# Neighbourhood attention plus a two-of-eight expert layer on one core: biases moved into the normalised row

## The chip, the cores and the metric

The kernel runs on one core of a Trainium2 chip. The metric is the device time of one execution in microseconds; a shown time is the median of several runs. TensorE is called PE, VectorE DVE, ScalarE ACT, GpSimd POOL and SyncE SP below, as in the profile.

## The reference, cut to what matters

There are 16 x 512 = 8192 tokens of width 128, all float32.

```
xn  = (x - mean(x)) / sqrt(var(x) + 1e-5)                 # per token, no gain and no offset
q,k,v = xn @ w_q + b_q, xn @ w_k + b_k, xn @ w_v + b_v    # 16 heads of 8
attn  = softmax over a window of 7 neighbours (3 before, 3 after, same sequence)
out1  = attn(v) @ w_o + b_o
logits = xn @ Wg.T + bg                                   # 8 experts
out2  = sum over the 2 best experts of gate * 2 * gelu(xn @ W1[e].T) @ W2[e].T   # rank 64 each
result = x + out1 + out2
```

The sum of a normalised row is zero, since its mean has been taken off. So `xn @ W` equals `xn @ (W - 1 w_last)`, where `w_last` is the last row of `W`, and the last row of that difference is zero.

## The kernel before, in words

Each of the 128 partitions holds 64 tokens in a row, so that most neighbours of a token are in slots of the same partition; three tokens on either side (the halo, 6 per partition) are loaded and projected beside them. The 64 slots are worked in eight groups of eight (`GROUPS`, `GROUP`), and each engine has its order of work written out by hand; they are tied by semaphores alone.

The projections are done in float32r with two-part splits, three matmuls for each product: high by low, low by high, high by high. `project(n, b)` on PE does the eight slots of group n. For each slot `project_position` first issues a bias matmul (L936: a stationary tile of ones, `ones_r`, against `bias_r`, 264 wide for k, q and gate logits; v gets no bias here) and then three matmuls 392 wide (L939) into one of three PSUM banks; ACT copies the bank out in `group_in` (L519, L521, L525). The bias of v goes through the output: one small matmul computes `b_v @ w_o` (L1108) in the preamble, and DVE adds it to `b_o` (L890 to L894). `experts_out` starts its PSUM bank with another bias matmul (L997: `ones_r` against the 128-wide output row read four times over). The halo has its own `project_halo` with the same `project_position`, 256 wide and 128 wide for the bias.

The loop body of PE for step t is: the rest of the attention output of t-1, score transposes of t, `gates_T(t+1)`, `project(t+2)`, `experts_out(t)`, `hidden(t+1)`, half of the attention output of t, `transposes(t+3)`. So `project(3)` to `project(7)` are in the bodies of steps 1 to 5, and `project(2)` in that of step 0, while `project(0)`, `project(1)` and `project_halo` are in the preamble.

The gates of a group go through DRAM: SP writes `gT` to `gates_dram` (L298) and reads it back spread over 64 partitions per expert (L307, four DMAs of 512 KB); POOL multiplies `hid` with them (`gated`, L424) before `experts_out`.

In the preamble ACT issues the loads of constants and weights, one behind another on its queue: `const_sb` (L458), `wp_raw` (L459), `b_proj` (L460), `b_o` (L461), `b_v` (L463), `w1_raw` (L464), `w_out` (L465), `w2_sb` (L466). SP issues group 0 of `X` (L279), the halo rows in four DMAs (L283 and L286, of 15 and 112 rows, and of 112 and 15 rows), and then the other seven groups of `X` one after another, each issued when the one before has landed (L289). DVE's preamble is, in program order: statistics of group 0 (L665), statistics of the halo (L865), `split` of the projection weights into high and low part (L859, L860), three bias operations (L871 to L873), `early_normalise(0)` (L675), statistics of group 1, `low_part(0)` (L683), `split` of `w1`, and so on. PE warms up on 48 transposes of the constant tile (L1100), then does `transposes(0)` (L922), waits for `s_prep` at `PREP_PROJ` and does `project(0)`.

Of the kernel before, what the change touches and what calls it, by code (L numbers as in the profile page):

```python
# [53 lines left out]
B_PROJ = W_ALL - DIM  # L54
B_ALL = B_PROJ + DIM
# [32 lines left out]
def attention_and_experts(nc, x, w_proj, b_proj, bv, wo, bo, w1, w2, const, out):  # L88
# [6 lines left out]
    with ExitStack() as ctx:  # L95
# [20 lines left out]
        bias_r = sb("bias_r", [P, B_ALL], f32r)  # L116
# [56 lines left out]
        bias_raw = early(0, 64, B_ALL)  # L173
        bias_hi = early(0, 64, B_ALL).bitcast(f32r)
        bv_col = early(0, P, 1)
        bv_rep = early(0, P, 64)
# [35 lines left out]
        s_zero = sem("s_zero")  # L212
        s_prep = sem("s_prep")
        s_bvo = sem("s_bvo")
# [241 lines left out]
        def _(act):  # L456
# [3 lines left out]
            act.dma_start(bias_raw[:, 0:B_PROJ], b_proj).then_inc(s_bias, 16)  # L460
            act.dma_start(bias_raw[:, B_PROJ:], bo.rearrange("(a n) -> a n", a=1).broadcast_to([64, DIM]))\  # L461
                .then_inc(s_bias, 16)
            act.dma_start(bv_col, bv.rearrange("(p a) -> p a", a=1)).then_inc(s_bias, 16)  # L463
            act.dma_start(w1_raw, w1).then_inc(s_w1, 16)  # L464
            act.dma_start(w_out[:], wo).then_inc(s_w2in, 16)  # L465
            act.dma_start(w2_sb[:], w2.rearrange("(c p) n -> p c n", p=P)).then_inc(s_w2in, 16)  # L466

            def normalise(n):

                rstd, shift = group_rows[3:]  # L470
                act.wait_ge(s_norm, n + 1)
                act.wait_ge(s_xT, 2 * n)
                for j in range(GROUP):
                    last = act.activation(xn[:, j, :], X[:, bass.ds(n * GROUP + j, 1), :], ACT.Identity,
                                          bias=shift[:, j:j + 1], scale=rstd[:, j:j + 1])
                last.then_inc(s_xn, 1)

            def normalise_halo():
                rstd, shift = halo_rows[3:]
                act.wait_ge(s_halo_norm, 1)  # L480
                for j in range(HALO):
                    last = act.activation(halo_xn[:, j, :], XH[:, j, :], ACT.Identity,
# [60 lines left out]
            def q_in(t, h):  # L543
# [4 lines left out]
                elif h == 0:  # L548
                    act.wait_ge(s_halo_kv_sb, HALO)
                else:  # L550
                    act.wait_ge(s_prep, PREP_BV_IN)
# [102 lines left out]
        def _(dve):  # L654
            nc.vector.memset(bias_r[:].bitcast(f32), 0.0).then_inc(s_zero, 1)
            nc.vector.memset(gates[:], 0.0).then_inc(s_zero, 1)
            nc.vector.memset(ones_r[:].bitcast(f32), 1.0).then_inc(s_zero, 1)

# [9 lines left out]
            def early_normalise(n):  # L668
# [5 lines left out]
                for j in range(GROUP):  # L674
                    last = nc.vector.tensor_scalar(xn[:, j, :], X[:, n * GROUP + j, :], rstd[:, j:j + 1],  # L675
# [180 lines left out]
            def split(hi, lo, raw, arrived, count):  # L856

                dve.wait_ge(arrived, count)
                prepared(nc.vector.tensor_copy(hi, raw), wait=True)  # L859
# [4 lines left out]
            for j in range(HALO):  # L864
                last = nc.vector.bn_stats(halo_rows[0][:, j, :], XH[:, j, :])  # L865
            last.then_inc(s_halo_stat, 1)
            split(wp_hi[:], wp_lo[:], wp_raw, s_wp, 16)
            dve.wait_ge(s_bias, 16 * 3)
            dve.wait_ge(s_zero, 3)
            proj = slice(0, B_PROJ)  # L870
            prepared(nc.vector.tensor_copy(bias_hi[:, proj], bias_raw[:, proj]), wait=True)  # L871
            prepared(nc.vector.tensor_copy(bias_r[0:1, proj], bias_hi[0:1, proj].bitcast(f32)))
            prepared(nc.vector.tensor_tensor(bias_r[32:33, proj], bias_raw[32:33, proj],  # L873
                                             bias_hi[32:33, proj].bitcast(f32), ALU.subtract))
# [4 lines left out]
            prepared(nc.vector.tensor_copy(bv_rep, spread(bv_col, [0, 64])))  # L879
            assert prep[0] == PREP_BV  # L880
            split(w1_hi[:], w1_lo[:], w1_raw, s_w1, 16)
# [11 lines left out]
            prepared(nc.vector.tensor_copy(bias_r[0:1, full], bias_hi[0:1, full].bitcast(f32)))  # L893
            prepared(nc.vector.tensor_tensor(bias_r[32:33, full], bias_raw[32:33, full],  # L894
                                             bias_hi[32:33, full].bitcast(f32), ALU.subtract))
# [16 lines left out]
        def _(pe):  # L912
# [195 lines left out]
            nc.tensor.matmul(qbank[1][0:64, 0:DIM], bv_rep, w_out[:], start=True, stop=True)\  # L1108
                .then_inc(s_bvo, 1)
# [54 lines left out]
```

## Time and profile before

| | |
|---|---|
| median of 3 runs | 294.89 us (294.69 to 295.21) |
| the profiled execution's own time | 293.56 us |
| its span, first to last instruction | 291.8 us |
| mean granted TensorE clock | 0.988 of full speed |
| PE, DVE, POOL, ACT busy | 93%, 88%, 72%, 60% of the span |

The span is what the rows below are counted in, from its start. The profiled execution took 1.76 us more than its span, and 1.33 us less than the median of the runs shown. In a row of the trace, a clock of 1.00 is 2.4 GHz and one of 0.50 is 1.2 GHz.

### The profile page before, as it was taken

Reading aid. Unit: us, or ns where it says so; the run is one execution under the profiler, and the core shown is the slowest. Engines: PE = TensorE matmul, PEld = TensorE weight load, DVE = VectorE, ACT = ScalarE, POOL = GpSimd, SP = SyncE. Lnnn points to the kernel's source line nnn. Section 1 sums busy time; section 2 is a strip of 40 time slices with the busy share of each in tenths; the row PEclk is TensorE's granted clock in tenths of the full one; section 3 lists DMA queues with packets and bytes.
Section 4 is the critical chain, followed back from the end, with each engine's and each line's share of the span. In section 5 each row is a group of like instructions: output and inputs, shape, how many; then the busy total and the mean of one; then the engine's idle time right before and its main releaser. Section 6 shows DMA issues by size and latency. Waiting matters only on the chain.

```text
span 291.8 us, 5357 instructions
## 1 busy us (share of the span) xinstructions
PE 270.4 (93%) x1992; PEld 253.8 (87%) x1992; DVE 255.9 (88%) x341; ACT 175.6 (60%) x431; POOL 211.3 (72%) x246
## 2 busy tenths in 40 slices
PE   2979888997879999999999999999999999999985
PEld 2877678986769989998899889998999899999975
DVE  3867699989997999998899989997999789999993
ACT  1088973993629854894749763985576463844300
POOL 2864427889699999779995999566877689739510
PEclk9979999999999999999999999999999999999979
DMA  6644229001910590158002940257015600590102
GB/s 197 210 136 136 93 73 216 5 0 47 218 32 1 166 201 0 51 147 171 0 1 81 200 88 0 79 124 163 3 73 150 145 2 0 133 224 12 72 0 75
DMA packets 13542, 27.18 MB, mean 93 GB/s; under 512 B 1230, under 2 KB 3020, under 8 KB 13516
## 3 DMA queue, kind: packets, MB, share of 16 engines
q1 hardware_dynamic: 12108, 25.82, 35.1%
q10 hardware_dynamic: 1408, 1.01, 1.2%
q8 instruction: 16, 0.26, 0.4%
q14 instruction: 10, 0.08, 0.1%
HBM read 22.37 MB, written 4.46 MB: 92 GB/s over the span
## 4 chain that ended last, share of the span: by engine, by line
PE 70%; DMA 10%; DVE 9%; POOL 4%; ACT 3%; issue 2%; SPq 1%; POOLq 0%; ACTq 0%
PE ybank L1002 16%; PE chain L1056 15%; PE front L1024 10%; PE front L939 7%; DMA spread_gates<-gates_dram 7%; PE chain L980 6%; PE ybank L1064 4%; PE chain L1024 3%; POOL hid L424 3%; PE chain L939 3%; PE front L922 2%; DMA prod<-in_x_dram 2%; PE front L936 2%; DVE prod L748 1%; DVE qbank L757 1%
## 5 line engine op out<-in xcount | busy, mean ns | idle before, releaser
L424 POOL TENSOR_TENSOR hid<-hid,spread_gates 128x512 f32<-128x512 f32 x64 | 84.7, 1356 | 18.2 <-DMA spread_gates<-gates_dram 15.5
L748 DVE TENSOR_TENSOR prod<-qbank,KV 128x3584 f32<-128x3584 f32 x16 | 62.2, 3889 | 10.0 <-PE chain L1056 7.6
L802 DVE TENSOR_TENSOR prod<-sc,KV 128x3584 f32<-128x3584 f32 (+1 forms) x22 | 63.9, 2929 | 1.6 <-POOL sc L413 1.6
L1002 PEld LDWEIGHTS ybank<-w_sb,hid 128*128 128x128 f32 x512 | 59.7, 192 | 0.7
L1002 PE MATMUL ybank<-w_sb,hid 128*128 128x128 f32 x512 | 59.7, 275 | 0.0
L1056 PE MATMUL chain<-const_sb,prod 128*128 128x128 f32 x448 | 53.3, 278 | 4.2 <-DVE prod L802 4.2
L1056 PEld LDWEIGHTS chain<-const_sb,prod 128*128 128x128 f32 x448 | 51.1, 144 | 6.2 <-DVE prod L802 2.2
L413 POOL TENSOR_TENSOR sc<-sc,srec 128x448 f32<-128x448 f32 x16 | 26.9, 1686 | 17.5 <-DVE srec L794 17.5
L535 ACT ACTIVATE hid<-front 128x512 f32<-128x512 f32 x48 | 28.5, 598 | 11.7 <-PE front L1024 8.1
L567 ACT ACTIVATE oT_sb<-chain 128x512 f32<-128x512 f32 x16 | 9.6, 598 | 40.4 <-PE chain L1056 40.4
L757 DVE TENSOR_REDUCE qbank<-prod 128x448 f32<-128x3584 f32 x8 | 31.1, 3894 | 0.2
L339 POOL TENSOR_TENSOR group_mean<-group_st 128x8 f32<-128x8 f32 x8 | 16.0, 2006 | 19.4 <-DVE group_st L665 19.3
L980 PE MATMUL chain<-const_sb,prod 128*112 128x128 f32 x256 | 29.3, 273 | 0.0
L980 PEld LDWEIGHTS chain<-const_sb,prod 128*112 128x112 f32 x256 | 28.5, 174 | 0.0
L519 ACT ACTIVATE KV<-front 128x256 f32<-128x256 f32 x48 | 19.7, 410 | 6.7 <-PE front L939 5.7
L1024 PE MATMUL front<-x_hi,w_lo 128*128 128x512 f32 x48 | 20.2, 421 | 0.1
L559 ACT ACTIVATE sc<-qbank 128x448 f32<-128x448 f32 x16 | 16.5, 1034 | 5.2 <-DVE qbank L782 5.1
L1024 PE MATMUL front<-x_hi,w_hi 128*128 128x512 f32 x48 | 19.0, 395 | 0.0
L1024 PE MATMUL front<-x_lo,w_hi 128*128 128x512 f32 x48 | 18.9, 394 | 0.0
L577 ACT ACTIVATE scT<-chain 112x512 f32<-112x512 f32 x8 | 4.8, 598 | 23.2 <-PE chain L980 23.2
L339 POOL TENSOR_TENSOR group_rstd<-group_rstd,const_sb 128x8 f32<-128x8 f32 x24 | 16.8, 699 | 1.9
L380 POOL TENSOR_TENSOR X<-X,oT_sb 128x512 f32<-128x512 f32 x14 | 17.7, 1288 | 0.0
(148 smaller groups left out, 569.4 us busy)
## 6 DMA issues: line engine op xcount, KB each, us to landing
spread_gates<-gates_dram SPq DMA_DIRECT2D x32, 512.0 KB, 8.6
X<-in_x_dram SPq DMA_DIRECT2D x8, 512.0 KB, 3.6
out_dram<-X SPq DMA_DIRECT2D x7, 512.0 KB, 2.8
out_dram<-X SPq DMA_DIRECT2D x2, 256.0 KB, 2.1
prod<-in_x_dram SPq DMA_DIRECT2D x2, 168.0 KB, 4.6
prod<-in_w_dram ACTq DMA_DIRECT2D x1, 256.0 KB, 5.5
w_sb<-in_w_dram ACTq DMA_DIRECT2D x1, 256.0 KB, 6.1
gates_dram<-gT SPq DMA_DIRECT2D x8, 32.0 KB, 2.5
```

The source lines that it names most:

```text
L339: nc.gpsimd.tensor_tensor(out, in0, in1, alu).then_inc(done, 1)
L413: nc.gpsimd.tensor_tensor(sc[h][:], sc[h][:], spread(srec[h][:, 0:1], [1, HW], [0, WINDOW]), ALU.mult).then_inc(s_prob, 1)
L424: nc.gpsimd.tensor_tensor(hid[:, i, :], hid[:, i, :], spread_gates[:, m, h * HD:(h + 1) * HD], ALU.mult).then_inc(s_hidg, 1)
L535: act.activation(hid[:, i, :], rounds[i % 3][:], ACT.Gelu).then_inc(s_hid, 1)
L748: nc.vector.tensor_tensor(spread(prod[h][:, 0, 0:1], [DIM, WINDOW], [WINDOW * DIM, HALF], [1, DIM]), spread(qbank[h][:, 0:1], [0, WINDOW], ...
L757: nc.vector.tensor_reduce(qbank[1][:, 0:HALF * WH], spread(prod[1][:, 0, 0:1], [HEAD_DIM, HALF * WH], [1, HEAD_DIM]), AX, ALU.add).then_in ...
L802: last = nc.vector.tensor_tensor(spread(prod[h][:, 0, first * DIM:first * DIM + 1], [HD, WINDOW], [HEAD_DIM, pairs], [1, HEAD_DIM]), sprea ...
L939: last = nc.tensor.matmul(bank[:, 0:width], a, b[:, 0:width], start=False, stop=i == 2, skip_group_check=True)
L980: last = nc.tensor.matmul(chain[0][0:WH, j * P:(j + 1) * P], p, ident, is_transpose=True, start=d == 0, stop=d == HEAD_DIM - 1)
L1002: last = nc.tensor.matmul(ybank[h][:, j * DIM:(j + 1) * DIM], hid[:, h * CHUNKS + m, j * P:(j + 1) * P], w2_sb[:, m, :], start=False, stop ...
L1024: last = nc.tensor.matmul(rounds[i % 3][:], a[:, m * P:(m + 1) * P], c[:, h * HALF:(h + 1) * HALF, :], start=a is w1_lo, stop=a is w1_hi a ...
L1056: last = nc.tensor.matmul(chain[h][:, j * P:(j + 1) * P], prod[h][:, k, j * DIM:(j + 1) * DIM], ident, is_transpose=True, start=k == 0, st ...
```

## The change

The last row of each projection weight and of `w1` is subtracted from all the others on DVE; the last row of the weight tile then holds the bias (for `w1`: zero), and the last element of each normalised row is a constant 1, set once, with the normalisation writing 127 elements. Both bias matmuls of the projection, the `b_v @ w_o` matmul and what hangs on it are gone. The subtrahend `w_last` is a tile of 128 partitions by 904 elements (392 for the projections, 512 for `w1`): rows 0 to 126 are one DRAM row read 127 times, row 127 is zero. The output bias row is loaded 512 wide instead of 128.

```diff
-B_PROJ = W_ALL - DIM
-B_ALL = B_PROJ + DIM
+FREE = DIM - 1
...
-        bias_r = sb("bias_r", [P, B_ALL], f32r)
+        bias_r = sb("bias_r", [P, HD], f32r)
...
+        w_last = early(0, P, W_ALL + CHUNKS * P)
+        bias_raw = early(0, 64, HD)
+        bias_hi = early(1, 64, HD).bitcast(f32r)
...
             act.dma_start(wp_raw, w_proj).then_inc(s_wp, 16)
-            act.dma_start(bias_raw[:, 0:B_PROJ], b_proj).then_inc(s_bias, 16)
-            act.dma_start(bias_raw[:, B_PROJ:], bo.rearrange("(a n) -> a n", a=1).broadcast_to([64, DIM]))\
-                .then_inc(s_bias, 16)
-            act.dma_start(bv_col, bv.rearrange("(p a) -> p a", a=1)).then_inc(s_bias, 16)
+            act.dma_start(w_last[0:FREE, :], w_end[0:1, :].broadcast_to([FREE, W_ALL + CHUNKS * P]))\
+                .then_inc(s_wp, 16)
+            act.dma_start(w_last[FREE:P, :], w_end[1:2, :]).then_inc(s_wp, 16)
             act.dma_start(w1_raw, w1).then_inc(s_w1, 16)
+            act.dma_start(bias_raw, bass.AP(bo.tensor, 0, [[0, 64], [0, HALF], [1, DIM]])).then_inc(s_bias, 16)
...
-                    last = act.activation(xn[:, j, :], X[:, bass.ds(n * GROUP + j, 1), :], ACT.Identity,
+                    last = act.activation(xn[:, j, 0:FREE], X[:, bass.ds(n * GROUP + j, 1), 0:FREE], ACT.Identity,
...
-                else:
-                    act.wait_ge(s_prep, PREP_BV_IN)
...
+            nc.vector.memset(xn[:, :, FREE:DIM], 1.0).then_inc(s_one, 1)
+            nc.vector.memset(halo_xn[:, :, FREE:DIM], 1.0).then_inc(s_one, 1)
...
-            def split(hi, lo, raw, arrived, count):
+            def split(hi, lo, raw, end, arrived, count):
 
                 dve.wait_ge(arrived, count)
+                prepared(nc.vector.tensor_tensor(raw, raw, end, ALU.subtract), wait=True)
                 prepared(nc.vector.tensor_copy(hi, raw), wait=True)
                 prepared(nc.vector.tensor_tensor(lo, raw, hi.bitcast(f32), ALU.subtract))
...
-            split(wp_hi[:], wp_lo[:], wp_raw, s_wp, 16)
-            dve.wait_ge(s_bias, 16 * 3)
-            dve.wait_ge(s_zero, 3)
-            proj = slice(0, B_PROJ)
-            prepared(nc.vector.tensor_copy(bias_hi[:, proj], bias_raw[:, proj]), wait=True)
-            prepared(nc.vector.tensor_copy(bias_r[0:1, proj], bias_hi[0:1, proj].bitcast(f32)))
-            prepared(nc.vector.tensor_tensor(bias_r[32:33, proj], bias_raw[32:33, proj],
-                                             bias_hi[32:33, proj].bitcast(f32), ALU.subtract))
+            split(wp_hi[:], wp_lo[:], wp_raw, w_last[:, 0:W_ALL], s_wp, 16 * 3)
...
-            prepared(nc.vector.tensor_copy(bv_rep, spread(bv_col, [0, 64])))
-            assert prep[0] == PREP_BV
-            split(w1_hi[:], w1_lo[:], w1_raw, s_w1, 16)
+            split(w1_hi[:], w1_lo[:], w1_raw, w_last[:, W_ALL:], s_w1, 16)
...
-            dve.wait_ge(s_bvo, 1)
-            full = slice(B_PROJ, B_ALL)
-            prepared(nc.vector.tensor_tensor(bias_raw[:, full], qbank[1][0:64, 0:DIM], bias_raw[:, full],
-                                             ALU.add), wait=True)
-            prepared(nc.vector.tensor_copy(bias_hi[:, full], bias_raw[:, full]), wait=True)
...
+            dve.wait_ge(s_bias, 16)
+            dve.wait_ge(s_zero, 3)
+            prepared(nc.vector.tensor_copy(bias_hi, bias_raw), wait=True)
...
             def project_position(bank, hi, lo, width):
-
-                nc.tensor.matmul(bank[:, DIM:width], ones_r[:], bias_r[:, 0:width - DIM],
-                                 start=True, stop=False, skip_group_check=True)
                 for i, (a, b) in enumerate(((hi, wp_lo), (lo, wp_hi), (hi, wp_hi))):
-                    last = nc.tensor.matmul(bank[:, 0:width], a, b[:, 0:width], start=False,
-                                            stop=i == 2, skip_group_check=True)
+                    last = nc.tensor.matmul(bank[:, 0:width], a, b[:, 0:width], start=i == 0, stop=i == 2)
...
-                nc.tensor.matmul(ybank[h][:], ones_r[:],
-                                 spread(bias_r[:, B_PROJ:B_PROJ + 1], [0, HALF], [1, DIM]),
-                                 start=True, stop=False, skip_group_check=True)
+                nc.tensor.matmul(ybank[h][:], ones_r[:], bias_r[:], start=True, stop=False, skip_group_check=True)
...
+            pe.wait_ge(s_one, 2)
             transposes(0)
...
-            nc.tensor.matmul(qbank[1][0:64, 0:DIM], bv_rep, w_out[:], start=True, stop=True)\
-                .then_inc(s_bvo, 1)
...
+    w_proj = _np.concatenate([a["L0_attn_w_v"], a["L0_attn_w_k"], a["L0_attn_w_q"], a["L0_ffn_Wg"].T], axis=1)
+    b_proj = _np.concatenate([a["L0_attn_b_v"], a["L0_attn_b_k"], a["L0_attn_b_q"], a["L0_ffn_bg"]])[None]
+    w1 = a["L0_ffn_W1"].reshape(EXPERTS * RANK, DIM).T
+    w_end = _np.concatenate([w_proj[FREE:], w1[FREE:]], axis=1)
...
+        "w_proj": _np.concatenate([w_proj[:FREE], b_proj]),
+        "w1": _np.concatenate([w1[:FREE], _np.zeros_like(w1[FREE:])]),
+        "w_end": _np.concatenate([w_end, _np.zeros_like(w_end)]),
```

## Rows read from the trace of the kernel before

**Rows 1.** The page, section 4: shares of the chain that ended last.
```profile
PE 70%; DMA 10%; DVE 9%; POOL 4%; ACT 3%; issue 2%; SPq 1%; POOLq 0%; ACTq 0%
```

**Rows 2.** Windows: start:end, length, engines busy (instructions), PE clock, DMA share, GB/s.
```profile
60.00:78.00 18.00, 15.45 (x109) 13.38 (x108) 16.79 (x27) 11.85 (x22) 14.68 (x19) 1.00 0.32 80
155.80:187.50 31.70, 31.62 (x241) 29.89 (x240) 29.32 (x36) 22.14 (x56) 27.29 (x29) 1.00 0.36 86
```

**Rows 3.** The chain in order of time: start, length (us), what.
```profile
8.34 1.26 DVE halo_st L865 x6
...
41.30 12.37 DMA spread_gates<-gates_dram
...
86.65 0.33 PE chain L1037
...
263.49 3.90 DVE prod L748
```

**Rows 4.** Timeline of PE in `project(6)`: start, length, line, out<-in.
```profile
182.56 0.28 PE L936 MATMUL front<-bias_r,ones_r 128*128 128x264 f32 x1
182.68 0.34 PE L939 MATMUL front<-wp_lo,x_hi 128*128 128x392 f32 x1
...
183.22 0.28 PE L936 MATMUL chain<-bias_r,ones_r 128*128 128x264 f32 x1
```

**Rows 5.** Timeline of PE in `project(0)`: bias matmuls of its second and third slot.
```profile
17.54 0.42 PE L936 MATMUL front<-bias_r,ones_r 128*128 128x264 f32 x1
18.74 0.42 PE L936 MATMUL chain<-bias_r,ones_r 128*128 128x264 f32 x1
```

**Rows 6.** Timeline of ACT behind the exponentials of one step, same columns.
```profile
187.97 0.48 ACT L519 ACTIVATE KV<-front 128x256 f32<-128x256 f32 x1
...
188.50 0.46 ACT L519 ACTIVATE KV<-front 128x256 f32<-128x256 f32 x1
```

**Rows 7.** Timeline of DVE in one step; in brackets idle before, and its releaser.
```profile
170.52 3.89 DVE L748 TENSOR_TENSOR prod<-qbank,KV 128x3584 f32<-128x3584 f32 x1 [0.67 <-PE chain L1056]
...
176.31 3.89 DVE L748 TENSOR_TENSOR prod<-qbank,KV 128x3584 f32<-128x3584 f32 x1 [0.43 <-PE chain L1056]
```

**Rows 8.** Timeline of the preamble, DVE and the ACT queue.
```profile
1.68 0.53 ACTq L460 DMA_DIRECT2D prod<-in_b_proj_dram  x1
...
9.51 0.35 DVE L859 CAST wp_hi<-prod 128x392 fp32r<-128x392 f32 x1
9.89 0.57 DVE L860 TENSOR_TENSOR wp_lo<-prod,wp_hi 128x392 fp32r<-128x392 f32 x1
10.38 0.28 DVE L871 CAST prod<-prod 64x264 fp32r<-64x264 f32 x1
...
11.52 2.14 DVE L675 TENSOR_SCALAR xn<-X,group_rstd,group_shift 128x128 f32<-128x128 f32 x8
...
20.10 2.14 DVE L675 TENSOR_SCALAR xn<-X,group_rstd,group_shift 128x128 f32<-128x128 f32 x8 [2.53 <-POOL group_shift L370]
```

**Rows 9.** The page, section 3: DMA queue, packets, MB, share of 16 engines' span.
```profile
q1 hardware_dynamic: 12108, 25.82, 35.1%
```

**Rows 10.** DMA issues, a pair of halo loads and a load of `X`: KB each, us to landing.
```profile
prod<-in_x_dram SPq DMA_DIRECT2D x2, 22.5 KB, 4.8
...
X<-in_x_dram SPq DMA_DIRECT2D x8, 512.0 KB, 3.6
```

**Rows 11.** Windows with columns as in rows 2: `X` and weights; `X` alone; the gates' spread.
```profile
3.50:4.00 0.50, 0.00 (x0) 0.00 (x0) 0.00 (x0) 0.00 (x0) 0.00 (x0) 1.00 1.02 394
...
21.00:22.00 1.00, 1.00 (x8) 1.00 (x8) 1.00 (x5) 0.95 (x5) 0.00 (x0) 1.00 0.93 381
...
45.00:47.00 2.00, 2.00 (x21) 2.00 (x20) 2.00 (x4) 0.57 (x1) 0.70 (x2) 1.00 1.02 237
```

**Rows 12.** Timeline of DVE at the end of its preamble, same columns as rows 7.
```profile
30.19 0.33 DVE L894 TENSOR_TENSOR bias_r<-prod 1x128 fp32r<-1x128 f32 x1
32.66 3.89 DVE L748 TENSOR_TENSOR prod<-qbank,KV 128x3584 f32<-128x3584 f32 x1 [2.15 <-ACT qbank L552]
```

More of the change, by code:

```diff
@@ L85, in projected, with attention_and_experts @@
     return n * GROUP + j + 1
-def attention_and_experts(nc, x, w_proj, b_proj, bv, wo, bo, w1, w2, const, out):
+def attention_and_experts(nc, x, w_proj, w1, w_end, wo, bo, w2, const, out):
     f32, f32r = mybir.dt.float32, mybir.dt.float32r
@@ L172, in attention_and_experts @@
         w1_raw = early(0, P, CHUNKS * P)
[L173 to L176, printed above, removed]
+        w_last = early(0, P, W_ALL + CHUNKS * P)
+        bias_raw = early(0, 64, HD)
+        bias_hi = early(1, 64, HD).bitcast(f32r)
         halo_xn = early(1, P, HALO, DIM)
@@ L212, in attention_and_experts @@
         s_zero = sem("s_zero")
+        s_one = sem("s_one")
         s_prep = sem("s_prep")
-        s_bvo = sem("s_bvo")
         s_stat = sem("s_stat")
@@ L481, in normalise_halo @@
                 for j in range(HALO):
-                    last = act.activation(halo_xn[:, j, :], XH[:, j, :], ACT.Identity,
+                    last = act.activation(halo_xn[:, j, 0:FREE], XH[:, j, 0:FREE], ACT.Identity,
                                           bias=shift[:, j:j + 1], scale=rstd[:, j:j + 1])
@@ L674, in early_normalise @@
                 for j in range(GROUP):
-                    last = nc.vector.tensor_scalar(xn[:, j, :], X[:, n * GROUP + j, :], rstd[:, j:j + 1],
+                    last = nc.vector.tensor_scalar(xn[:, j, 0:FREE], X[:, n * GROUP + j, 0:FREE], rstd[:, j:j + 1],
                                                    shift[:, j:j + 1], ALU.mult, ALU.add)
@@ L886, in _ @@
             choose(0)
-            dve.wait_ge(s_bvo, 1)
-            full = slice(B_PROJ, B_ALL)
-            prepared(nc.vector.tensor_tensor(bias_raw[:, full], qbank[1][0:64, 0:DIM], bias_raw[:, full],
-                                             ALU.add), wait=True)
-            prepared(nc.vector.tensor_copy(bias_hi[:, full], bias_raw[:, full]), wait=True)
-            prepared(nc.vector.tensor_copy(bias_r[0:1, full], bias_hi[0:1, full].bitcast(f32)))
-            prepared(nc.vector.tensor_tensor(bias_r[32:33, full], bias_raw[32:33, full],
-                                             bias_hi[32:33, full].bitcast(f32), ALU.subtract))
+            dve.wait_ge(s_bias, 16)
+            dve.wait_ge(s_zero, 3)
+            prepared(nc.vector.tensor_copy(bias_hi, bias_raw), wait=True)
+            prepared(nc.vector.tensor_copy(bias_r[0:1, :], bias_hi[0:1, :].bitcast(f32)))
+            prepared(nc.vector.tensor_tensor(bias_r[32:33, :], bias_raw[32:33, :],
+                                             bias_hi[32:33, :].bitcast(f32), ALU.subtract))
             assert prep[0] == PREP_ALL
@@ L1129 @@
 LAST_PARTS = 4
-PREP_PROJ, PREP_BV, PREP_W1, PREP_BV_IN, PREP_ALL = 5, 6, 8, 9, 12
+PREP_PROJ, PREP_W1, PREP_ALL = 3, 6, 9
 def kernel(**inputs):
@@ L1141 @@
     a = {k: _np.asarray(v) for k, v in inputs.items()}
-    b_proj = _np.zeros((64, B_PROJ), _np.float32)
-    b_proj[0::32] = _np.concatenate([a["L0_attn_b_k"], a["L0_attn_b_q"], a["L0_ffn_bg"]])
+    w_proj = _np.concatenate([a["L0_attn_w_v"], a["L0_attn_w_k"], a["L0_attn_w_q"], a["L0_ffn_Wg"].T], axis=1)
+    b_proj = _np.concatenate([a["L0_attn_b_v"], a["L0_attn_b_k"], a["L0_attn_b_q"], a["L0_ffn_bg"]])[None]
+    w1 = a["L0_ffn_W1"].reshape(EXPERTS * RANK, DIM).T
+    w_end = _np.concatenate([w_proj[FREE:], w1[FREE:]], axis=1)
     arrays = {
         "x": a["L0_attn_hidden_states"],
-        "w_proj": _np.concatenate([a["L0_attn_w_v"], a["L0_attn_w_k"], a["L0_attn_w_q"],
-                                   a["L0_ffn_Wg"].T], axis=1),
-        "b_proj": b_proj,
-        "b_v": a["L0_attn_b_v"],
+        "w_proj": _np.concatenate([w_proj[:FREE], b_proj]),
+        "w1": _np.concatenate([w1[:FREE], _np.zeros_like(w1[FREE:])]),
+        "w_end": _np.concatenate([w_end, _np.zeros_like(w_end)]),
         "w_o": a["L0_attn_w_o"],
         "b_o": a["L0_attn_b_o"],
-        "w1": a["L0_ffn_W1"].reshape(EXPERTS * RANK, DIM).T,
         "w2": a["L0_ffn_W2"].transpose(0, 2, 1).reshape(EXPERTS * RANK, DIM),
```

## The prediction

> **What bounds the kernel now.** I read the chain of waits first. PE holds 70% of it, DMA 10% and DVE 9% [rows 1]. In order of time the chain begins in DVE's preamble behind the halo load, waits 12.37 us for the gates' spread at 41.30, comes back to PE at 86.65 and stays there for five rounds of the loop, until DVE takes over at 263.49 for the last products [rows 3]. Then the windows: in a round of 31.70 us PE is busy for 31.62, DVE for 29.32 and POOL for 27.29, while between 60 and 78 us PE is busy for 15.45 of 18.00 and DVE for 16.79 [rows 2]. So there are three stretches: a preamble to about 32 us in which DVE, the loads, ACT and PE hand work to one another, a stretch to 86.65 that DVE and the way of the gates through DRAM bound, and a stretch in which each PE microsecond is a microsecond of the kernel. The last timelines to read are PE in one `project`, DVE in a round, and DVE and the DMA queues in the first 12 us.
>
> **The gain on PE in the bound stretch.** A slot of `project` goes from one bias matmul at 182.56 to the next at 183.22, 0.66 us, and the first of the three wide matmuls starts 0.12 us behind the bias matmul [rows 4]. Starts are the measure and not the 0.28 us of one matmul, since matmuls overlap. `project(3)` to `project(7)` lie behind 86.65: 5 x 8 slots x 0.12 = 4.8 us. `project(2)`, and `project(1)` at 38 us, are under the cover of DVE and of the 12.37 us wait [rows 3]: nothing for those.
>
> Is something else late next? ACT empties a slot's bank in 0.53 us when it has a backlog (187.97 to 188.50 [rows 6]); a slot of PE will take 0.54, so ACT just keeps up, and exponentials in between fall behind as now, with three banks and `experts_out` between. DVE in a round waits 0.67 and 0.43 us for PE, 1.10 together [rows 7]; a round gets 0.96 shorter. So DVE has about 0.1 us left and PE still sets the round, by little. If both slack figures deceive, the whole 4.8 may be lost; that is the upper bound of this item, and its lower bound is the full 4.8. I take 4.8.
>
> **The gain in the preamble.** In `project(0)` a slot takes 1.20 us (17.54 to 18.74) [rows 5], against 0.66 at full clock [rows 4]: three of its slots ran at the lower level of 1.2 GHz after PE's pause behind the warm-up. A bias matmul there costs twice 0.12. So three slots at 0.24 and five at 0.12, 1.3 us. PE's pause will be longer now (below), and one slot more at the low clock would cost about 0.4. I take 1.0 of the bounds 0.8 and 1.3. Two halo slots on the chain give 2 x 0.1 = 0.2.
>
> **The DVE operations.** Before `early_normalise(0)`, the three bias operations went from 10.38 to 11.52 (1.14 us), and one subtraction 392 wide comes in, as long as that of L860, 0.57 [rows 8]. From the arrival of the weights to the first normalisation it will be 0.57 + 0.38 + 0.6 = 1.6 us (the 0.38 is 9.51 to 9.89), where it was 2.0. The subtraction for `w1`, 512 wide, costs 0.57 x 512/392 = 0.74; DVE idles 2.53 us behind it, ahead of the next normalisation [rows 8], so it is hidden. At the end of the preamble four operations of 128 columns become three of 512: up to 0.5 us more, hidden by 2.15 us of idle time [rows 12]. Without either cover they would cost 1.2 together. The memsets of the ones run while DVE has nothing. A normalised row of 127 in place of 128 and the bias matmul of `experts_out` (512 columns both ways) I put at nothing, with 0.5 us either way. The wait of `q_in` for DVE goes, but its engine stands behind the halo copies there: nothing.
>
> **The new load, and where it lands.** `w_last` is needed by the first `split`, and DVE has its program order: behind that wait stand the normalisation and statistics of every early group, so POOL, ACT and PE wait too. The load writes 127 partitions x 904 x 4 B = 459 KB, from one DRAM row read 127 times. What matters is over how many DMA engines it is dealt. The trace tells something: SP's queue has 12108 packets [rows 9]. The code's loads and stores on it are 61 DMAs with 11134 data rows (8 x 128 and 2 x (15 + 112) for `x`, 8 x 64 and 32 x 256 for the gates, 9 x 128 for the output). The other 974 are 59 x 16 + 2 x 15: one closing packet per engine used, with 15 engines in each of the two halo DMAs of 15 rows, and 16 in those of 112 and 128. Each is an equal deal: 8, 7 or 1 rows for each engine. 127 has no equal deal over 2 to 16 engines, and the kernel before loads its 127 halo rows as 112 and 15. I take it that this DMA goes to a single engine. The page "DMA: Bandwidth & Descriptors" of the Trainium skill has the rule in its section "Why a DMA increments its semaphore by 16 and not by 1": a DMA issued from SP or ACT uses the largest number up to 16 that divides the slowest dimension, and 127 rows all go to one; the counts above agree with it, though no DMA of 127 rows is in this trace.
>
> The rate of one engine: `X` alone moves at 381 GB/s with a share of 0.93, so 381 / (16 x 0.93) = 25.6 GB/s for an engine; `X` with the weights 394 / 16 = 24.6; the gates' spread, which also reads one DRAM row for many partitions, 237 / 16 = 14.8 [rows 11]. I take 24, near `X`, since in the spread all 16 engines read the same row at once, and here one does. The same engine has SP's loads beside it: its sixteenth of group 0 (33 KB) and the halo (12 KB), and of the later groups of `X`. Such a group lands in 3.6 us [rows 10]; with its 33 KB in turn with `w_last` it is about 5, so five of them fit before the end, 164 KB. In all 459 + 33 + 12 + 164 = 668 KB at 24 GB/s, 27.8 us. Its DMA takes the place in the queue that had its issue at 1.68 [rows 8]; data runs from about 3, and closing takes some 1 us: it lands at 32. The bounds: with 459 KB alone at 25.6 GB/s (17.9 us) it lands at 22; with the spread's rate (31.0 us) and seven groups (274 KB, 10.7 us) at 46. The Trainium skill's table of specifications on that page gives an engine about 27 GiB/s; by that figure the 668 KB would take 23 us, and the sum would be 5 us less.
>
> The first normalisation starts at 32 + 1.6 = 33.6 in place of 11.52 [rows 8]: 22.1 us later. None of this is hidden: PE has nothing but the transposes before `PREP_PROJ`, and what DVE, POOL and ACT do between 11.52 and 32 all needs that normalisation or stands behind it. Only POOL's halo chain and the `X` loads get done in the pause, and neither set the end there. The later loads of ACT's queue (`w1`, `w_out`, `w2`) have a share on the blocked engine too; `w1` is some 1 us behind `w_last` and wanted 6 us behind it.
>
> **The sum.** +22.1 - 4.8 - 1.0 - 0.2 = +16.1. The profiled execution took 293.56: 309.7. The median of the runs shown lies 1.33 above it, which I keep: 311.0.
>
> **The rivals.**
> *The load is spread over all engines (the side of faster).* If 127 rows are dealt unequally, the 459 KB and the wider bias row are 492 KB more at 394 GB/s, 1.25 us for the halo and all behind it; DVE saves 1.14 - 0.6; the sum is 0.7 - 6.0 = -5.3, or 289.6. For it: the rows of 15 and 112 do not exclude it. Against it: equal shares in all 61 DMAs, and the split of the halo. It decides as soon as `w_last` lands before about 16 us.
> *A slow single engine.* Reading one row over and over stays at 14.8 GB/s, and the load lands at 46: 14 us more, 325. For it: the gates' spread. Against: there every engine reads the same row.
> *The gain on PE is eaten up.* The single engine, and DVE or ACT sets the round as before: 311 + 4.8 = 315.8. For it: slack of 0.1 and 0.01 us. Against: DVE's waits for PE are 1.1 in every round.
>
> **How the numbers follow.** The forecast has 0.68, the slow engine 0.13, the eaten gain 0.05, the spread load 0.14 (0.02 of that with its gain gone, so within 0.2%). About 0.2% is what a measurement of this kernel can tell from no change. Slower is then 0.86, the same 0.02, faster 0.12. The likeliest case has 302 to 321 for itself (landing at 22 to 42); with a part of the slow engine I give 301 to 322, and leave out the spread load and the slowest end.
>
> **What would show it.** The gap of PE between the warm-up and `transposes(0)` grows by some 22 us; DVE waits for `w_last` ahead of the first `split`; DMA share in that stretch is near one sixteenth (0.06) between the `X` loads, some 25 GB/s; from the first normalisation on all is as before, with 0.54 us for a slot and rounds of 30.7. If DVE's first `split` begins before 12 us, the landing step is wrong; if rounds stay at 31.7, the step on PE is. A landing at another time with a share of one sixteenth means that only the rate was off.

## The result: 310.14 us, 5% slower, and the profile after

| | before | after |
|---|---|---|
| median of 4 runs | 295.05 us (294.69 to 295.92) | 310.14 us (308.74 to 310.77) |
| profiled execution, its span | 293.56, 291.8 | 308.74, 306.9 |
| mean granted clock | 0.988 | 0.95 |

The ratio is 1.050, with a 95% interval from 1.0455 to 1.0545. The forecast was 311.0 us. Medians and ratios in this document leave out an execution that took over 1.5% longer than the fastest of its kernel, which happened once, in E4. The kernel before was measured again beside each group of experiments, so what an experiment is held against differs a little (293.95 to 294.79 us). The chain that ended last, from the page of the changed kernel (shares, as in [rows 1]):

```profile
PE 66%; DMA 15%; DVE 7%; POOL 5%; ACT 3%; issue 2%; ACTq 0%; SPq 0%; POOLq 0%
```

And the same chain in order of time (start, length, what), to hold against [rows 3]:

```profile
2.25 27.70 DMA prod<-in_w_end_dram
...
31.45 2.14 DVE xn L673 x8
...
58.41 1.83 DMA gates_dram<-gT
...
106.41 0.33 PE chain L1019
106.74 1.08 PE front L924 x6
...
137.53 1.08 PE front L924 x6
...
278.80 3.91 DVE prod L746
```

The first link alone is 27.70 us of a load. The chain hangs it on the single row of the same tile, issued behind the 127 rows at 2.25; that issue holds ACT's queue until 13.54, 16 us before the tile is complete. The two loads of the tile are one event here. The rounds of the loop are 30.79 us apart (106.74, 137.53). DVE and the ACT queue in the preamble (start, length, engine, line, operation; in brackets the idle time before and its releaser):

```profile
29.96 0.57 DVE L857 TENSOR_TENSOR prod<-prod 128x392 f32<-128x392 f32 x1 [18.17 <-DMA prod<-in_w_end_dram]
...
1.68 0.54 ACTq L458 DMA_DIRECT2D prod<-in_w_end_dram  x1
2.25 11.29 ACTq L460 DMA_DIRECT2D prod<-in_w_end_dram  x1
13.57 0.36 ACTq L461 DMA_DIRECT2D prod<-in_w_dram  x1
```

DVE stands still for 18.17 us ahead of the first subtraction. In this stretch the windows (columns as in [rows 2]) show one busy DMA engine of sixteen (a share of 0.06 to 0.07, 23 to 29 GB/s) whenever the other fifteen are done with their parts of a group of `X`. The clock is still at 1.00 at 12 us, while PE works on its warm-up, and at 0.50 from 18 us on, PE having stood still since 13.3:

```profile
12.00:13.00 1.00, 1.00 (x11) 1.00 (x10) 0.00 (x0) 0.00 (x0) 0.81 (x5) 1.00 0.06 26
...
25.00:26.00 1.00, 0.00 (x0) 0.00 (x0) 0.00 (x0) 0.00 (x0) 0.00 (x0) 0.50 0.07 27
...
137.50:168.30 30.80, 30.71 (x233) 28.95 (x232) 29.27 (x36) 21.89 (x56) 27.76 (x30) 1.00 0.35 88
```

The last row is a round: PE is busy for 30.71 of 30.80 us, so it still sets the loop. Where the 15.1 us of span come from, each stretch read from the two chains:

| stretch | before | after | difference | forecast |
|---|---|---|---|---|
| start to first normalisation | 11.52 | 31.45 | +19.9 | +22.1 |
| from there to the first gates written | 25.93 | 26.96 | +1.0 | -1.2 |
| to the gates' transpose ahead of `project(3)` | 49.20 | 48.00 | -1.2 | 0 |
| to DVE's last products | 176.84 | 172.39 | -4.45 | -4.8 |
| to the end | 28.31 | 28.10 | -0.2 | 0 |

Four questions went to the chip: whether the single engine is the cause, or the repeated row, or the bytes; whether PE's gain is there by itself; why the second row has the wrong sign; and what the load does to other loads.

### The profile page after: what moved, and what is told of

The parts are those of the page before. It is cut to its first block, busy times and chain, and to the rows that moved or that the text cites. A ratio compares the mean times of both kernels' runs of the same rounds, so it can differ in the third digit from the quotient of the medians.

```text
span 306.9 us, 5213 instructions
## 1 busy us (share of the span) xinstructions
PE 265.7 (87%) x1920; PEld 247.6 (81%) x1920; DVE 256.4 (84%) x340; ACT 173.2 (56%) x431; POOL 212.2 (69%) x246
## 3 DMA queue, kind: packets, MB, share of 16 engines
q10 hardware_dynamic: 1506, 1.50, 1.8%
## 4 chain that ended last, share of the span: by engine, by line
PE 66%; DMA 15%; DVE 7%; POOL 5%; ACT 3%; issue 2%; ACTq 0%; SPq 0%; POOLq 0%
PE ybank L984 15%; PE chain L1038 14%; PE front L1006 10%; DMA prod<-in_w_end_dram 9%; PE front L924 6%; PE chain L964 6%; DMA spread_gates<-gates_dram 5%; POOL hid L422 4%; PE chain L1006 4%; PE ybank L1046 4%; PE front L910 3%; PE chain L924 2%; DVE prod L746 1%; DVE qbank L755 1%; DMA gates_dram<-gT 1%
## 5 line engine op out<-in xcount | busy, mean ns | idle before, releaser
L1038 PE MATMUL chain<-const_sb,prod 128*128 128x128 f32 x448 | 54.4, 278 | 4.3 <-DVE prod L800 4.2
L411 POOL TENSOR_TENSOR sc<-sc,srec 128x448 f32<-128x448 f32 x16 | 26.9, 1689 | 13.3 <-DVE srec L792 13.3
L910 PE MATMUL front<-const_sb,xn 128*128 128x128 f32 x64 | 10.6, 300 | 21.2 <-DVE xn L673 20.4
L910 PEld LDWEIGHTS front<-const_sb,xn 128*128 128x128 f32 x64 | 7.4, 151 | 25.5 <-issue 24.1
L924 PE MATMUL front<-wp_lo,x_hi 128*128 128x392 f32 x48 | 17.7, 369 | 2.8 <-DVE x_lo L681 2.8
```

The lines of the kernel that those rows point to most:

```text
L411: nc.gpsimd.tensor_tensor(sc[h][:], sc[h][:], spread(srec[h][:, 0:1], [1, HW], [0, WINDOW]), ALU.mult).then_inc(s_prob, 1)
L910: last = nc.tensor.transpose(front[h][:, j * P:(j + 1) * P], xn[:, h * HALF + j, :], ident)
L1038: last = nc.tensor.matmul(chain[h][:, j * P:(j + 1) * P], prod[h][:, k, j * DIM:(j + 1) * DIM], ident, is_transpose=True, start=k == 0, st ...
```

## Experiments on the load

**E1, 112 and 15 rows.** The same bytes into the same tile, by two DMAs whose row counts can be dealt out equally.

```diff
-            act.dma_start(w_last[0:FREE, :], w_end[0:1, :].broadcast_to([FREE, W_ALL + CHUNKS * P]))\
-                .then_inc(s_wp, 16)
+            for a, b in ((0, P - 16), (P - 16, FREE)):
+                act.dma_start(w_last[a:b, :], w_end[0:1, :].broadcast_to([b - a, W_ALL + CHUNKS * P]))\
+                    .then_inc(s_wp, 16)
```

> The kernel after, with the 127 repeated rows of the last weight row loaded as 112 + 15 rows instead of in one DMA; the same bytes from the same DRAM row. Theory S (one DMA of 127 rows is dealt to a single engine, because 127 has no equal deal): the load lands before 10 us, DVE's first split starts at 10 to 12 us instead of 29.96, and the time is 289 to 292 us. Theory R (what is slow is reading one DRAM row 127 times, however it is dealt): first split after 20 us, time above 300 us.

Measured: 289.60 us against 294.66, ratio 0.9825 (0.9765 to 0.9884). DVE's first operation on the weights starts without a wait for a load:

```profile
10.87 0.55 DVE L858 TENSOR_TENSOR prod<-prod 128x392 f32<-128x392 f32 x1
```

So 20 us of the changed kernel are the row count of one DMA. With the load dealt out, the change is a gain of 1.75%.

**E2 and E3, 127 and 128 different rows.** The row is now stored 127 times in DRAM, followed by the row of zeros. E2 loads 127 of these rows in one DMA, E3 all 128.

```diff
+            act.dma_start(w_last[0:FREE, :], w_end[0:FREE, :]).then_inc(s_wp, 16)    # E2
+            act.dma_start(w_last[FREE:P, :], w_end[FREE:P, :]).then_inc(s_wp, 16)    # E2
+            act.dma_start(w_last, w_end).then_inc(s_wp, 16)                          # E3
```

> The kernel after, but the subtrahend comes from 127 separate rows in DRAM (copies of the same values), still in one DMA of 127 rows. Theory S: nothing changes, first split at 28 to 32 us, time 308 to 311 us. Theory R: the load is fast, first split at 10 to 12 us, time 289 to 292 us.

> As the run with 127 separate rows, but the zero row comes in the same DMA, so that it has 128 rows. Theory S: 16 engines with 8 rows each, first split at 10 to 12 us, time 289 to 292 us, like the 112 + 15 run within 1 us. A theory that only the 459 KB count, by whatever engines: still near 310 us.

Measured: E2 309.67 us (one run); E3 290.04 against 294.66, ratio 0.9853 (0.9778 to 0.9927). DVE in E2 waits as in the changed kernel:

```profile
30.35 0.57 DVE L856 TENSOR_TENSOR prod<-prod 128x392 f32<-128x392 f32 x1 [18.27 <-DMA prod<-in_w_end_dram]
```

E3's page, its queue of ACT and the load:

```profile
q10 hardware_dynamic: 1520, 1.50, 1.9%
...
prod<-in_w_end_dram ACTq DMA_DIRECT2D x1, 452.0 KB, 6.8
```

One row more makes the load land after 6.8 us, though there are more bytes. Reading one row over and over costs nothing that can be seen: E2 has no repeated row and is as slow. The packet counts say the same by themselves. The changed kernel's page has this for the queue of ACT:

```profile
q10 hardware_dynamic: 1506, 1.50, 1.8%
```

Its loads write 1407 rows, the single row is one more, six of the DMAs use 16 engines (96 closing packets), and the single row closes with one. That is 1505; one closing packet is left for the 127 rows. E3 has 14 more: the 127 rows and the single row with a closing packet each (130) became 128 rows with sixteen (144).

**E6, no `X` beside it.** SP holds groups 1 to 7 of `X` until the three loads that `s_wp` counts have landed.

```diff
             with sp.Fori(1, GROUPS) as n:
+                sp.wait_ge(s_wp, 16 * 3)
```

> The kernel after, with the loads of groups 1 to 7 of X held back until the weights and the 127-row load have landed. It measures the rate of the single engine by itself. If the two queues share one engine's 24 GB/s, the load lands 5 groups x 33 KB / 24 GB/s = 5 to 7 us earlier, at 22 to 24 us. If its own rate is the limit (some 17 GB/s for rows of 3616 B), it lands at 29 to 30 us as now. The statistics of group 1 wait for the held load, so the time may not fall: 306 to 312 us.

Measured: 304.71 us (one run). DVE is released at 25.30, 4.7 us before the 29.96 of the changed kernel, and the stretch just ahead of it shows the load with nothing beside it (windows):

```profile
22.00:25.00 3.00, 0.00 (x0) 0.00 (x0) 0.00 (x0) 0.00 (x0) 0.00 (x0) 0.50 0.06 25
```

25 GB/s, near the 24 of the prediction. By this rate the 4.7 us are the part of the engine that groups of `X` had taken: at 24 GB/s that is 113 KB, or 3.4 groups of 33 KB.

**E8, two loads of 127 rows.** The 392 columns that the projections need go first, the 512 for `w1` follow; both stay at 127 rows.

```diff
+            act.dma_start(w_last[0:FREE, 0:W_ALL], w_end[0:1, 0:W_ALL].broadcast_to([FREE, W_ALL])).then_inc(s_wp, 16)
+            act.dma_start(w_last[FREE:P, 0:W_ALL], w_end[1:2, 0:W_ALL]).then_inc(s_wp, 16)
+            act.dma_start(w_last[0:FREE, W_ALL:], w_end[0:1, W_ALL:].broadcast_to([FREE, CHUNKS * P])).then_inc(s_w1, 16)
+            act.dma_start(w_last[FREE:P, W_ALL:], w_end[1:2, W_ALL:]).then_inc(s_w1, 16)
```

> The kernel after, with the 127-row load cut in two by columns: 392 columns for the projections first (199 KB), 512 columns for w1 behind (260 KB), each still 127 rows in one DMA. Theory S: the landing goes with the bytes on the single engine, first split at 13 to 16 us, the split of w1 waits until some 30 us, time 300 to 309 us. A theory that the single DMA has a long fixed cost: first split after 20 us.

Measured: 304.18 us (one run). The first wait of DVE ends at 18.00, later than the 13 to 16 that was expected, and a second wait comes in (timeline of DVE and of the ACT queue):

```profile
18.00 0.57 DVE L858 TENSOR_TENSOR prod<-prod 128x392 f32<-128x392 f32 x1 [8.02 <-DMA prod<-in_w_end_dram]
32.35 0.69 DVE L858 TENSOR_TENSOR prod<-prod 128x512 f32<-128x512 f32 x1 [4.75 <-DMA prod<-in_w_dram]
...
9.04 12.00 ACTq L461 DMA_DIRECT2D prod<-in_w_end_dram  x1
21.07 0.36 ACTq L462 DMA_DIRECT2D prod<-in_w_dram  x1
```

The issue behind the second load takes 12.00 us, so `w1` is issued only at 21.07. About 6 of the 20 us of E1 come back. Why the shorter rows came 2 us late is open; the second load, issued while the first was under way, may have taken a part of the engine, which no run separates.

**E7 and E12, the load alone.** The kernel before, with one more load of 127 rows of 904 elements into a tile that nothing reads. E7 puts it third in ACT's queue, E12 behind all others.

```diff
+            act.dma_start(unused[0:127, :], bass.AP(x.tensor, 0, [[0, 127], [1, 904]])).then_inc(s_unused, 16)
```

> The kernel before, with one more DMA of 127 rows of 904 elements at the same place in ACT's queue, into a tile that nothing reads; only the very end waits for it. It separates the waiting for this load from what the load takes from others. Theory W (the loss is the wait of DVE's first split): 295 to 298 us, the halo and weight loads some 1 to 3 us later through the shared engine. Theory C (contention on that engine and its queue is the loss): above 303 us. The weights queued behind it on ACT's queue have a share on the same engine, so w1 and the projection bias may well land only after 20 us, which would speak for C.

> The kernel before, with the 127-row load that nothing reads now behind all weight loads in ACT's queue instead of ahead of the biases. In the run with it ahead of them the time was 315.5 us though nothing waited for that load itself. Theory Q (what is lost is the queue behind such a load: the later loads' share on that one engine, and their issue): 294 to 297 us here. Theory C (sharing one engine with SP's X and halo loads is what costs): above 300 us.

Measured: E7 315.49 us against 294.66, ratio 1.0699 (1.0634 to 1.0765), slower than the changed kernel itself. E12 302.56 (one run). Both times theory C has it: W had 295 to 298 us for E7, Q had 294 to 297 for E12. E7's timeline:

```profile
2.25 11.41 ACTq L464 DMA_DIRECT2D prod<-in_b_proj_dram  x1
...
14.33 1.89 ACTq L467 DMA_DIRECT2D prod<-in_b_v_dram  x1
...
30.99 0.29 DVE L875 CAST prod<-prod 64x264 fp32r<-64x264 f32 x1 [18.41 <-DMA prod<-in_b_v_dram]
```

DVE waits for `b_v`, a load of 512 bytes in the same queue: first its issue is late, then it lands 16.64 us after that issue, when the unread load has gone. In E12 nothing stands behind the load in its queue, and the weights come in time. What suffers is SP. E12's chain:

```profile
5.13 7.29 DMA X<-in_x_dram
12.60 6.72 DMA X<-in_x_dram
...
26.43 6.80 DMA X<-in_x_dram
33.41 3.47 DMA X<-in_x_dram
...
40.74 0.34 SPq L291
41.29 3.15 DMA gates_dram<-gT
```

A group of `X` takes 6.7 to 7.3 us while the load runs and 3.5 when it is over ([rows 10] has 3.6). Each group goes over all 16 engines and lands with the slowest, and SP issues the groups one behind another, so it comes to the gates' write at 41.29, where the kernel before wrote them at 37.45. That is 3.8 of the 8 us. Another 2.9 are lost by the transposes ahead of `project(3)`, which start at 93.40 instead of 86.65: the two writes of gates on that way take 3.15 and 3.65 us, where they took 1.85 and 1.79. Behind these transposes PE runs at the lower clock for a while. Why the writes are slower is open.

## Experiments on PE

**E4, the bias matmuls gone and nothing else.** The kernel before without the bias matmul of `project_position`; the biases of k, q and the gates' logits are left out.

```diff
-                nc.tensor.matmul(bank[:, DIM:width], ones_r[:], bias_r[:, 0:width - DIM],
-                                 start=True, stop=False, skip_group_check=True)
```

> The kernel before without the bias matmul of each projected slot (the biases of k, q and the gate logits are left out of the computation); all else stays. It measures the gain on PE by itself. Theory P (each of the 40 slots behind the gates' wait gives 0.115 us, and nothing takes its place): rounds of 30.8 us, 1 us more from the preamble, time 288.5 to 290 us. Theory D (DVE or ACT sets the round next): rounds of 31.2 us or more, 291.5 us or above.

Measured: 287.68 us (285.70 to 289.08) against 293.95, ratio 0.9754 (0.9676 to 0.9832), more gain than the 288.5 to 290 of theory P. The rows below are from an execution of 291.14 us. Its later rounds are 30.67 us apart (chain):

```profile
120.58 1.06 PE front L937 x6
...
151.24 1.07 PE front L937 x6
...
181.91 1.08 PE front L937 x6
```

The gain on PE is real and whole in the loop, and neither DVE nor ACT takes it back. In this execution the round before these took longer, and its timeline shows why:

```profile
87.99 0.33 PE L1034 MATMUL chain<-const_sb,gates 128*128 128x128 f32 x1 [2.25 <-POOL gates L405]
...
88.70 0.34 PE L937 MATMUL front<-wp_lo,x_hi 128*128 128x392 f32 x1
88.88 0.34 PE L937 MATMUL front<-wp_hi,x_lo 128*128 128x392 f32 x1
...
89.52 0.53 PE L937 MATMUL chain<-wp_hi,x_lo 128*128 128x392 f32 x1
89.84 0.53 PE L937 MATMUL chain<-wp_hi,x_hi 128*128 128x392 f32 x1
```

1.5 us behind a wait of 2.25 us the same matmuls start 0.32 apart instead of 0.18. Something like it happens in the changed kernel at 50 us. Its PE timeline in the halo's part:

```profile
50.23 0.39 PE L924 MATMUL qbank<-wp_lo,spread_gates 128*128 128x256 f32 x1 [2.08 <-ACT KV L506]
...
51.28 0.40 PE L1006 MATMUL front<-x_lo,w_hi 128*128 128x512 f32 x1
51.51 0.53 PE L1006 MATMUL front<-x_hi,w_hi 128*128 128x512 f32 x1
51.84 0.63 PE L1006 MATMUL front<-x_hi,w_lo 128*128 128x512 f32 x1
52.27 0.63 PE L1006 MATMUL front<-x_lo,w_hi 128*128 128x512 f32 x1
```

The starts are 0.23 apart and then 0.43. The kernel before waits there too, for 1.47 us, and its clock stays at 1.00:

```profile
30.22 0.33 PE L936 MATMUL qbank<-bias_r,ones_r 128*128 128x128 f32 x1 [1.47 <-ACT KV L508]
```

But the longer wait does not bring the fall by itself. The profiled executions of E2, E3 and E6 have it too, with 2.09, 2.09 and 2.08 us, and keep 1.00 behind it. E3, timeline and windows:

```profile
30.95 0.39 PE L922 MATMUL qbank<-wp_lo,spread_gates 128*128 128x256 f32 x1 [2.09 <-ACT KV L504]
...
31.00:38.00 7.00, 6.07 (x30) 4.27 (x30) 5.24 (x4) 6.51 (x15) 2.76 (x4) 1.00 0.26 78
```

These three need 7.01 or 7.02 us from the fifth halo slot to the gates' write, the changed kernel 8.18 and E1 8.17. So the fall costs 1.16 us, and it came in five profiled executions (the changed kernel, E1, E5, E8, E11) and stayed away in three. The three that kept the clock there had paid in `project(0)`: five slots at the lower clock, where the changed kernel had four and E1 three. What decides between the two is not shown. In sum E1 and E3, where no load is late, need 25.70 and 25.61 us from the first normalisation to the gates' write, only 0.2 to 0.3 less than the 25.93 of the kernel before.

**E5 and E11, a longer warm-up.** If the long pause of PE ahead of `transposes(0)` explains the wrong sign (theory K), a warm-up that lasts until the weights are there must take it away. E5 has 172 transposes in place of 48, E11 has 232.

> The kernel after with 172 warm-up transposes in place of 48, so that PE works through the wait for the 127-row load. Theory K (the stretch from the first normalisation to the gates' write is 1.0 us longer than before, where 1.2 us less was forecast, because PE's clock is at 1.2 GHz after the long pause): that stretch falls from 26.96 to 24.5 to 25.5 us and the time to 307 to 309 us. Rival (the stretch is longer because ACT and POOL do their preamble work later in it): no change, 309.5 to 311 us.

> The kernel after with 232 warm-up transposes, to reach up to the first normalised rows at 33 us; in the run with 172 they ended at 26.7, the clock had fallen again by 32 us and nothing was gained. Theory K: transposes(0) run at 2.4 GHz, 0.9 us sooner, and the stretch from the first normalisation to the gates' write falls from 26.96 to 25.7 to 26.2 us. Rival: it stays at 26.8 or more.

Measured: E5 309.16 us against 293.95, ratio 1.0495 (1.0429 to 1.0562). Its warm-up ended at 26.73, and the clock was at 0.50 again by 32, so it says nothing for or against K. In E11 (310.96 us, one run) it lasted; its PE timeline, and that of the changed kernel behind it:

```profile
34.09 1.07 PE L910 MATMUL front<-const_sb,xn 128*128 128x128 f32 x8 [1.33 <-DVE xn L673]
```

```profile
33.72 1.94 PE L910 MATMUL front<-const_sb,xn 128*128 128x128 f32 x8 [20.44 <-DVE xn L673]
```

The stretch from the first normalisation to the gates' write is 25.79 us (31.81 to 57.60) against 26.96, so 1.17 us of it are the cold start: the transposes and one slot of `project(0)`. The kernel as a whole is not faster: from the gates' transpose to DVE's last products it took 173.9 us instead of 172.4. The chain has these 1.5 us in the first of the rounds, 32.33 long, where it takes 1.35 us for six matmuls at its start and 1.90 for six more a little later, instead of 1.08:

```profile
107.66 1.35 PE front L924 x6
...
109.99 1.90 PE front L924 x6
...
139.99 1.08 PE front L924 x6
```

The clock is at 0.50 there, behind a wait of 1.78 us for the gates, as in E4 behind 2.25 and in E8 behind 2.19. The kernel before waits 2.02 us at this place and E1 2.06, and both keep 1.00.

**E9, E1 with PE kept busy in the halo's wait.** 18 idle transposes into a bank that is free there.

```diff
+                    if j == len(halo_banks):
+                        for _ in range(18):
+                            nc.tensor.transpose(qbank[1][:, 0:P], ident, ident)
```

> The 112 + 15 kernel with 18 idle transposes of the constant tile in the place where PE waits 2.1 us between the fourth and the fifth halo slot. In the 112 + 15 run the granted clock fell to 1.2 GHz behind that wait (31 to 34 us) and the third and later chunks of hidden(0) ran at 0.43 us a matmul instead of 0.23; the kernel before, with its bias matmuls and a wait of 1.5 us, kept 2.4 GHz there. Theory H (that fall ate the gain of the preamble): the clock stays at 1.00 from 22 to 38 us, the stretch from the first normalisation to the gates' write falls from 25.70 to 24.5 to 24.9 us, time about 288.6 us. Rival (the clock is of no matter there, the chain is bound by ACT): the stretch stays at 25.5 or more, time 289.6 us.

Measured: 288.14 us against 294.79, ratio 0.9778 (0.9727 to 0.983). The windows of E1 and of E9 at this place:

```profile
30.00:32.00 2.00, 2.00 (x9) 1.81 (x10) 0.51 (x1) 1.81 (x6) 1.84 (x3) 0.65 0.37 150
32.00:34.00 2.00, 2.00 (x6) 1.52 (x6) 1.73 (x1) 1.55 (x4) 0.91 (x2) 0.50 0.72 199
```

```profile
30.00:32.00 2.00, 1.89 (x13) 1.56 (x12) 1.07 (x2) 1.93 (x7) 1.69 (x5) 1.00 0.75 240
32.00:34.00 2.00, 1.89 (x8) 1.23 (x8) 1.24 (x1) 1.98 (x4) 1.50 (x2) 1.00 0.36 41
```

With the filling the clock stays at 1.00, and from the fifth halo slot to the gates' write it takes 7.02 us (30.53 to 37.55) against 8.17 in E1 (29.91 to 38.08) and 7.23 in the kernel before. The whole stretch from the normalisation is 25.37 us, between the 24.5 to 24.9 of theory H and the 25.5 of its rival: four slots of `project(0)` ran at the lower clock, where E1 had three. Of the 1.0 us by which the span of E9 is shorter than that of E1, 0.33 lie in this stretch and 0.68 in the next one, up to the transposes ahead of `project(3)`, where the edit does nothing. And since E2, E3 and E6 kept the clock without any filling, this one trace does not prove that the filling kept it. The four runs of E9 all lie below the four of E1, but the intervals of the two ratios overlap.

**E10, all together.** 128 rows as in E3, but the projections' columns first and those of `w1` behind `w1`; filling in the halo's wait as in E9 and ahead of `project(0)`; 62 transposes of warm-up.

```diff
-            act.dma_start(w_last, w_end).then_inc(s_wp, 16)
+            act.dma_start(w_last[:, 0:W_ALL], w_end[:, 0:W_ALL]).then_inc(s_wp, 16)
             act.dma_start(w1_raw, w1).then_inc(s_w1, 16)
+            act.dma_start(w_last[:, W_ALL:], w_end[:, W_ALL:]).then_inc(s_w1, 16)
...
+            for _ in range(12):
+                nc.tensor.transpose(qbank[1][:, 0:P], ident, ident)
...
-WARM_UP = 48
+WARM_UP = 62
```

> A version meant to beat both: 128 separate rows for the subtrahend, loaded in two DMAs of 128 rows, the projections' 392 columns first and w1's 512 columns behind the w1 load; 18 idle transposes in the halo wait, 12 between transposes(0) and project(0), and a warm-up of 62. Theory H: project(0) runs at 2.4 GHz too (four slots at 0.54 instead of 0.98 us, 1.5 us), halo load up to 0.5 us earlier; time 286.5 to 288 us. Rival (ACT, which needs 0.52 to 0.54 us a slot, or POOL's group statistics bound project(0)'s successors): 288 to 289 us.

Measured: 287.48 us (286.7 to 288.95) against 294.79, ratio 0.9765 (0.9708 to 0.9823). The clock is granted in full throughout (page):

```profile
PEclk9999999999999999999999999999999999999999
```

The first normalisation starts at 11.63 and the gates are written at 35.92, a stretch of 24.29 us, 1.6 less than before the change. This version beats both kernels, by 2.35% and by about 7%. Its interval overlaps that of E9, so what the order of the loads adds beside the filling is not told apart. It is the only kernel here in which the clock stays up through the whole preamble, and the only one that shows the gain forecast for it.

## Why the prediction was right, and where it was not

**The landing: right mechanism, 2 us off.** The 127 rows went to one engine. That step rested on the rows of 8, 7 and 1 per engine in SP's count [rows 9] and on the Trainium skill's page "DMA: Bandwidth & Descriptors", section "Why a DMA increments its semaphore by 16 and not by 1", by which 127 rows have one engine; E1, E2, E3 and the count of 1506 packets agree with it. Its rate was near the 24 GB/s assumed: 25 in E6, below the 27 GiB/s (29 GB/s) that the prediction quotes beside it. The mis-sized term is the number of `X` groups that share the engine: five were assumed at about 5 us each, but a group took 7 to 8 us, so that about 3.3 had gone through. 613 KB in place of 668 are 2.3 us less, and the load landed at 29.95, not 32. The assumption behind the 5 us, that the two loads get the engine in turn, fell: in the 7 us of one group the engine moved some 170 KB (an estimate, at 24 to 25 GB/s), of which the group had 33.

**PE's gain in the bound stretch: right.** A slot takes 0.54 us and a round 30.79; 4.45 us of the 4.8 came. In five projections of eight slots that is 0.11 for a slot instead of 0.12. DVE and ACT kept up, as E4 shows without the load.

**The gain in the preamble: the step that failed.** Forecast was -1.2, and the stretch got 1.03 longer, an error of 2.2 us. The prediction allowed 0.4 for one more slot at the low clock. It did not count that `transposes(0)` would run at the lower clock too (1.94 us for 1.09), and it did not see the second fall of the clock at all: in the profiled execution, behind a halo wait that grew from 1.47 to 2.08 us, the matmuls of `hidden` ran at half speed, 8.18 us from the fifth halo slot to the gates' write (50.23 to 58.41) where it was 7.23. These two are 0.85 + 0.95 = 1.80; without them the stretch would have been 0.77 shorter, the sign and two thirds of the forecast. E11 takes away the first. The second is absent in E2, E3, E6 and E9, and there this part takes 7.01 or 7.02 us; but in these kernels `project(0)` has four or five slots at the lower clock, where the kernel before had three. So what the prediction got wrong is wider than one fall: it took the matmuls out at the clock that the kernel before had had in each place, and in all of these kernels but E10 the lower clock took most of the gain back, or more. The halo wait grows because PE is through sooner. From DVE's first difference of the gates (`g_dif`) to PE's fifth halo slot it is 3.74 us before (26.48 to 30.22) and 3.73 after (46.50 to 50.23): ACT does an exponential, a table load of 1.28 us and three pieces of `hid` in it before it empties the first halo bank. PE ends its fourth halo slot 2.27 us behind `g_dif` before and 1.65 after.

**Not forecast: -1.2 us** from the gates' write to the transpose ahead of `project(3)`. No edit of the change lies there. In the nine other kernels with the new code (E1, E2, E3, E5, E6, E8, E9, E10, E11) this stretch is between 48.2 and 50.0 us, and the changed kernel, with 48.00, is just below them. I take it for the play of that stretch between DVE, POOL and the DRAM way, and leave it open.

**The sum.** The errors were -2.2, +2.2, -1.2 and +0.35, and -0.2 behind the loop: together -1.0 on 309.7, the 308.74 of the profiled execution. The two large ones cancel. The median then came 1.40 above that execution, as 1.33 had been assumed. The forecast is so close by luck; its range isn't.

**The rivals.** The spread load, at 289.6 us, is refuted by the landing. Its price agrees with E1, where the load is spread, to the figure (289.60), but by luck too: it was 5.3 us below the kernel before, with 1.2 of them from the preamble's stretch, and E1's span is 4.5 below, with 0.23 from there. The slow single engine (14.8 GB/s) is refuted by E6. The eaten gain is refuted by the rounds of 30.8 and 30.7 us.

## What to carry to other kernels

Look at the row count of every DMA before looking at its bytes: 127 rows went to one engine here, while 15, 112 and 128 were dealt out in equal parts, and 112 + 15 or 128 rows cost 20 us less for the same data. Such a load is to be priced for what is around it too, for the loads behind it on its queue and for each load of another queue that has a share on its engine, even if nobody waits for it. And where PE waits some 2 us for another engine, give the work behind the wait a chance of running at the lower clock, which one trace cannot rule out; taking matmuls away can lengthen such a wait. Filling the waits with idle matmuls is worth a trial: E10, which did it throughout, kept its clock and has the lowest median, though its interval overlaps that of E9.

## What the runs showed of the hardware

- The DMA issued behind the 127-row load on the same queue held the queue for 11.29 us (11.41 in E7, 9.73 in E6 with no `X` beside it; in E8, behind loads of 199 and 260 KB, 6.46 and 12.00); in E1 the issue in this place took 0.23. The loads behind it landed late as well: `w1` 17.0 us after its issue in the changed kernel, `b_v` 16.64 in E7.
- The clock fell from 2.4 to 1.2 GHz behind PE waits of 1.74 us (kernel before, in `project(0)`, after a wait of 0.69 with 1.09 us of work between), 1.78 (E11), 2.08 (changed kernel), 2.10 (E1) and 2.25 (E4). It did not fall behind 1.47 and 2.02 us (kernel before), 2.06 (E1) and 2.08 to 2.09 (E6, E2, E3). The length of the last wait alone does not decide it.
- A queue does not get an equal part of a shared engine: with both loads in packets of some 4 KB, a group of `X` took 7 to 8 us for 33 KB of the 170 or so that the engine moved (an estimate from 24 to 25 GB/s).
